# Two-layer fusion transformer: the first layer's norm, keys and values on 128 partitions

### What does this kernel compute?

```python
h = tok(x, w1, b1, w2, b2, pos_emb)                 # windows of 4x4 tokens, 8 heads
h = concatenate([h, txt], axis=1)                   # (4, 3168, 64)
h = h + attn0(layernorm(h), W_qkv, b_qkv, W_proj, b_proj)   # full attention, 4 heads of 16
h = h + ffn0(layernorm(h))                          # 6 experts, top 2
h = h + attn1(layernorm(h), Wqkv, bqkv, W0, b0)     # a diagonal of the attention, 8 heads of 64
h = h + ffn1(layernorm(h))                          # 8 experts, top 1
```

### Which lines change?

Each image's tokens are laid out in two halves, one on the lower 64 partitions, the other on the upper 64 with the text behind it (`WIDE` = 1600 columns, 13 pairs of tiles, the last of 64 columns). `turn`, `wk` and `wv` become block-diagonal 128x128 weights, so that one matmul treats two tiles; a step takes two pairs, 21 steps in all. Turning back is an ordinary matmul with the identity, into the upper or lower half of the lanes, in place of a transpose. The biases of keys and values are added by ScalarE and VectorE. The copy of the raw rows moves from VectorE to ScalarE. The rows' DRAM layout becomes partition-major. Rows and key parts have two buffers; one row buffer lies in the key tensor of the last image, whose rows of ones GpSimd sets later. Only the first list's queries are made between steps, at steps 14 and 15; their transfers are issued by GpSimd behind the first gather. The other queries come from unit 20 on.

```diff
+HALF_T = IMG // 2
+WIDE = HALF_T + TXT
+PAIRS = -(-WIDE // P)
+NV = 2 * PAIRS
+TAIL = WIDE - (PAIRS - 1) * P
...
-        h_rows = (dram("h_rows0", [N, 2 * C]), dram("h_rows1", [2 * N, 2 * C]))
+        h_rows = (dram("h_rows0", [P * NV, 2 * C]), dram("h_rows1", [2 * P * NV, 2 * C]))
         k_parts = (dram("k_parts0", [3 * C, N], BF16), dram("k_parts1", [2 * 3 * C, N], BF16))
-        rows_of = lambda k: h_rows[k > 0][(k > 0) * (k - 1) * N:][0:N]
+        rows_of = lambda k: h_rows[k > 0][(k > 0) * (k - 1) * P * NV:][0:P * NV].rearrange("(q v) c -> q v c", q=P)
...
+        flat_rows = lambda k: (Ks[:, ORDER[-1]].rearrange("p h n -> p (h n)").bitcast(F32) if k == 1 else rows_all)[:, 0:NV * 2 * C]
+        rows_k = lambda k: flat_rows(k).rearrange("p (v a c) -> p v a c", v=NV, a=2)
...
-        CK = [(k, s, t, min(3, NT - t), P if t + 3 < NT else min(P, N - t * P)) for k, s in enumerate(ORDER) for t in range(0, NT, 3)]
+        CK = [(k, s, j, min(2, PAIRS - j), P if j + 1 < PAIRS else TAIL) for k, s in enumerate(ORDER) for j in range(0, PAIRS, 2)]
         per, n_ck = len(CK) // NS, len(CK)
         HALF = per // 2
-        width = lambda i: min(3 * P, N - CK[i][2] * P)
+        HALF_C = 2 * HALF * P
+        FULL = (PAIRS - 1) * P
+        width = lambda i: CK[i][3] * P if CK[i][4] == P else TAIL
...
-        AT = {g: s for g, s in zip(range(groups_to[1]), (per + 6, per + 7, 2 * per + 6, 2 * per + 7))}
-        LATE = range(groups_to[1], n_qg)
-        late_unit = lambda n: 26 + 4 * n
+        AT = {0: 2 * per, 1: 2 * per + 1}
+        LATE = range(groups_to[0], n_qg)
+        late_unit = lambda n: 20 + 4 * n
...
-                for p, src in enumerate((h_rows[0], h_rows[1][0:N], h_rows[1], h_rows[1])):
+                for p, src in enumerate((h_rows[0], h_rows[1][0:P * NV], h_rows[1], h_rows[1])):
                     if p < NS:
                         rows_gone(pool, p)
                     for t in range(col0[p] // P, col0[p + 1] // P):
                         pool.indirect_dma_start(G[:, t].rearrange("p a c -> p (a c)"), None, src, bass.IndirectOffsetOnAxis(
                             ap=row_of[:, t:t + 1], axis=0)).then_inc(q_in[p], 16)
+                    if p == 0:
+                        queries_out(pool, 0)
+                        queries_stack(pool, 0)
+
+                pool.wait_ge(bw_done, 2 * per)
+                pool.memset(Ks[ROWS:P, ORDER[-1]], 1.0).then_inc(ones_ready, 1)
+                pool.wait_ge(ones_ready, 1)
...
-                        m = min(P, N - (t0 + t) * P)
-                        last = pe.matmul(pb[0:m, FW[i % 2], t * 2 * C:(t + 1) * 2 * C], hT[:, s, (t0 + t) * P:(t0 + t) * P + m], turn[:],
+                        last = pe.matmul(pb[0:m, FW[i % 2], t * 4 * C:(t + 1) * 4 * C], hT[:, s, (t0 + t) * P:(t0 + t) * P + m], turn[:],
...
-                        last = pe.transpose(pb[0:C, BW, t * P:t * P + m], rows[0:m, t0 + t, 1, :], ident[0:m, 0:m])
+                        j = t0 + t
+                        for u in range(2):
+                            last = pe.matmul(pb[u * C:u * C + C, BW, t * P:t * P + m], rows_k(k)[0:m, 2 * j + u, 1, :], ident[0:m, 0:m],
+                                             start=True, stop=True, tile_position=(0, u * C))
...
-                    pe.matmul(pb[C:P, KEY[i % 2], 0:w], wk[:], xT[:, i % 2, 0:w], start=True, stop=True, tile_position=(0, C)).then_inc(k_done, 1)
+                    pe.matmul(pb[:, KEY[i % 2], 0:w], wk[:], xT[:, i % 2, 0:w], start=True, stop=True).then_inc(k_done, 1)
                     wait(pe, v_ready, i)
-                    for t in range(n):
-                        last = pe.matmul(pb[0:m, VAL, t * C:(t + 1) * C], xT[:, i % 2, t * P:t * P + m], wv[:], start=True, stop=True)
+                    if m == P:
+                        for t in range(n):
+                            last = pe.matmul(pb[:, VAL, t * P:(t + 1) * P], xT[:, i % 2, t * P:(t + 1) * P], wv[:], start=True, stop=True)
+                    else:
+                        for lane, at, u in ((0, 0, 0), (TXT, 0, 1), (2 * TXT, TXT, 1)):
+                            last = pe.matmul(pb[lane:lane + TXT, VAL, 0:C], xT[:, i % 2, at:at + TXT], wv[:, u * C:u * C + C],
+                                             start=True, stop=True, tile_position=(0, lane))
...
+                def raw(i):
+                    k, s, t0, n, m = CK[i]
+                    if k >= 2:
+                        half = int(i % per >= HALF)
+                        act.wait_ge(rows_out[half], 16 * (k - 1))
+                    act.activation(rows_k(k)[0:m, 2 * t0:2 * (t0 + n), 0, :],
+                                   pb[0:m, FW[i % 2], 0:n * 4 * C].rearrange("p (v a c) -> p v a c", a=2, c=C)[:, :, 0, :],
+                                   ACT.Copy).then_inc(raw_ready, 1)
...
                     act.wait_ge(k_done, i + 1)
-                    if k:
-                        act.wait_ge(k_out[i % per >= HALF], 16 * k)
-                    act.activation(kparts[:, 0, t0 * P:t0 * P + w], pb[C:P, KEY[i % 2], 0:w], ACT.Copy).then_inc(p0_ready, 1)
+                    if k >= 2:
+                        act.wait_ge(k_out[i % per >= HALF], (32, 64)[i % per >= HALF] * (k - 1))
...
+    def both(w):
+        z = np.zeros((2, w.shape[0], 2, w.shape[1]), np.float32)
+        z[0, :, 0], z[1, :, 1] = w, w
+        return z.reshape(2 * w.shape[0], 2 * w.shape[1])
+    d["turn"] = both(np.concatenate([np.eye(C), np.eye(C) - 1 / C], 1).astype(np.float32))
...
+    d["wk"], d["bk"] = both(wq[C:2 * C].T), half(bq[C:2 * C, None])
+    d["wv"], d["bv"] = both(wq[2 * C:3 * C].T), np.broadcast_to(bq[2 * C:3 * C], (P, C))
```

More of the change, by code:

```diff
@@ L165, in _ @@
                 pe.wait_ge(first_in, 16 * FIRST)
-                pe.wait_ge(s_zeroed, 2)
+                pe.wait_ge(zeroed, 3)
                 def project(g):
                     wait(pe, kv_ready, g)
-                    rows = X[:, g * WS * SIDE:(g + 1) * WS * SIDE].rearrange("c (r w s) -> c w r s", r=WS, s=WS)
+                    b, r = divmod(g, WR)
+                    lane, at = r // HW * C, b * HALF_T + r % HW * WS * SIDE
+                    rows = X[lane:lane + C, at:at + WS * SIDE].rearrange("c (r w s) -> c w r s", r=WS, s=WS)
                     for s in range(3):
                         for half in range(2):
-                            last = pe.matmul(p_proj[half * C:half * C + C, s * HT:(s + 1) * HT], w1[C:P, s, :],
-                                             rows[:, half * HW:(half + 1) * HW], start=True, stop=True, tile_position=(C, half * C))
+                            last = pe.matmul(p_proj[half * C:half * C + C, s * HT:(s + 1) * HT], w1[lane:lane + C, s, :],
+                                             rows[:, half * HW:(half + 1) * HW], start=True, stop=True, tile_position=(lane, half * C))
                     last.then_inc(proj_done, 1)
@@ L362, in out @@
                     b, r = divmod(g, WR)
-                    rows = hT[:, b, r * WS * SIDE:(r + 1) * WS * SIDE].rearrange("c (r t w s) -> c t w r s", r=WS, t=2, s=WS)
+                    lane, at = r // HW * C, r % HW * WS * SIDE
+                    rows = hT[lane:lane + C, b, at:at + WS * SIDE].rearrange("c (r t w s) -> c t w r s", r=WS, t=2, s=WS)
                     for half in range(2):
@@ L488, in phase_t @@
         v_rows = dram("v_rows", [2 * P, NT * G0 * (D0 + 1)])
[L490 to L493, removed]
+        halves = XH[:, :].bitcast(BF16)
+        qparts = [halves[C:P, 2 * Q0[p]:2 * Q0[p] + 3 * n * P].rearrange("p (a n) -> p a n", a=3) for p, n in enumerate(TILES)]
+        kparts_of = lambda k: halves[:, 2 * KP0 + k % 2 * 3 * WIDE:2 * KP0 + (k % 2 + 1) * 3 * WIDE].rearrange("p (a n) -> p a n", a=3)
+        wq, wk, bk, wv, bv, turn, ident, row_of, k_row_of, v_row_of = (consts[n] for n in CONSTS)
         identh = sb("identh", [P, P], BF16)
-        rows = rows_all[:, 0:NT * 2 * C].rearrange("p (t a c) -> p t a c", t=NT, a=2)
-        sq = sb("sq", [P, 2, 3, C])
-        rest = sb("rest", [P, 2, QC])
+        flat_rows = lambda k: (Ks[:, ORDER[-1]].rearrange("p h n -> p (h n)").bitcast(F32) if k == 1 else rows_all)[:, 0:NV * 2 * C]
+        rows_k = lambda k: flat_rows(k).rearrange("p (v a c) -> p v a c", v=NV, a=2)
+        sq = sb("sq", [P, 2, 4, C])
+        rest = sb("rest", [P, 2, 2 * P])
         restq = sb("restq", [P, 2, QW])
-        stat = sb("stat", [P, 2, 3, 3])
-        xT = sb("xT", [C + 1, 2, QC])
+        stat = sb("stat", [P, 2, 3, 4])
+        xT = sb("xT", [P, 2, 2 * P])
         xTq = sb("xTq", [C + 1, 2, QW])
@@ L577, in rows_gone, with keys_gone, queries_out, queries_stack @@
             eng.wait_ge(rows_out[0], 16 * (k + 1))
-            eng.wait_ge(rows_out[1], 32 * (k + 1))
+            eng.wait_ge(rows_out[1], 16 * (k + 1))
+        def keys_gone(eng, k):
+            eng.wait_ge(k_out[0], 32 * (k + 1))
+            eng.wait_ge(k_out[1], 64 * (k + 1))
         def parts_gone(eng):
-            eng.wait_ge(q_out, 16 * len(TILES))
```

(80 more changed lines are left out.)

109 lines of the change are left out of this document (51 added, 58 removed).

### Where does the old version spend its time?

The page is one execution under the profiler, slowest core; times in us unless marked ns, Lnnn a source line. Parts: engine busy times, 40 slices in busy tenths (PEclk is TensorE's granted clock), DMA queues, the critical chain, the costliest instruction groups (busy, mean ns, idle before and its releaser), DMA issues. The chain is left out here.

```text
span 1706.5 us, 32719 instructions; the slowest of 8 cores (1669.0 to 1706.5 us)
## 1 busy us (share of the span) xinstructions
PE 1527.7 (90%) x9716; PEld 901.2 (53%) x9716; DVE 1214.9 (71%) x2268; ACT 997.3 (58%) x1942; POOL 450.7 (26%) x474
## 2 busy tenths in 40 slices
PE   4999989976999999999999689738999999999968
PEld 3777756531343433333334355337888888886412
DVE  6777644456898999888760344418989999999724
ACT  4555533422565665776776133215999999999430
POOL 5788701130001000000000242433434444440202
PEclk9999955555899999999999586857999999999658
DMA  6000005696502000000000000000000000000000
GB/s 69 2 3 2 3 19 95 124 162 108 98 2 79 2 1 2 2 1 1 2 2 1 15 1 6 12 19 1 1 1 1 1 1 1 1 1 1 1 0 10
DMA packets 49305, 36.46 MB, mean 21 GB/s; under 512 B 32397, under 2 KB 44400, under 8 KB 49073
## 3 DMA queue, kind: packets, MB, share of 16 engines
q1 hardware_dynamic: 46466, 28.44, 9.6%
q0 software_dynamic: 2352, 5.93, 1.6%
q10 hardware_dynamic: 320, 0.00, 0.0%
HBM read 21.39 MB, written 12.98 MB: 20 GB/s over the span
## 5 line engine op out<-in xcount | busy, mean ns | idle before, releaser
L944 DVE TENSOR_REDUCE t_mx<-t_ps 128x1 f32<-128x454 f32 (+1 forms) x721 | 416.9, 624 | 75.9 <-PE t_ps L756 53.7
L1058 ACT ACTIVATE rows<-t_ps 128x512 f32<-128x512 f32 (+5 forms) x500 | 328.1, 704 | 150.1 <-PE t_ps L772 144.6
L1596 DVE TENSOR_REDUCE nmx_all<-c_ps 128x1 f32<-128x912 f32 (+3 forms) x416 | 380.2, 975 | 31.1 <-PE c_ps L1515 30.4
L1684 ACT ACTIVATE c_ps<-c_ps,nmx_all 128x912 f32<-128x912 f32 (+3 forms) x416 | 372.2, 900 | 34.1 <-DVE nmx_all L1596 31.7
L1515 PE MATMUL c_ps<-c_stackq,c_stackk 128*128 128x456 f32 (+2 forms) x1456 | 361.2, 387 | 11.2 <-DVE c_stackk L1589 6.3
L1515 PEld LDWEIGHTS c_ps<-c_stackq,c_stackk 128*128 128x128 f32 (+1 forms) x1456 | 254.4, 189 | 84.0 <-issue 61.2
L756 PE MATMUL t_ps<-Ks,Qs 96*128 96x454 bf16 (+1 forms) x700 | 254.3, 379 | 27.2 <-issue 12.0
L772 PE MATMUL t_ps<-Qs,Ks 99*128 99x256 bf16 (+5 forms) x1000 | 220.5, 303 | 7.1 <-ACT rows L1058 4.3
L784 PE MATMUL t_ps<-rows,V 128*17 128x256 f32 (+5 forms) x2000 | 186.1, 442 | 0.7 <-ACT rows L1058 0.7
L756 PEld LDWEIGHTS t_ps<-Ks,Qs 96*128 96x128 bf16 x700 | 65.1, 98 | 185.5 <-issue 168.4
L772 PEld LDWEIGHTS t_ps<-Qs,Ks 99*128 99x128 bf16 (+1 forms) x1000 | 89.0, 99 | 100.3 <-issue 55.7
(11 more groups left out here) (244 smaller groups left out, 1914.4 us busy)
## 6 DMA issues: line engine op xcount, KB each, us to landing
Ks<-k_parts SPq DMA_DIRECT2D x18, 396.0 KB, 14.5
h_rows<-rows SPq DMA_DIRECT2D x6, 768.0 KB, 5.0
XH<-in_x SPq DMA_DIRECT2D x3, 729.0 KB, 10.4
k_parts<-XH SPq DMA_DIRECT2D x3, 612.0 KB
k_parts<-XH SPq DMA_DIRECT2D x3, 576.0 KB
v_rows<-V SPq DMA_DIRECT2D x2, 850.0 KB, 17.0
Qs<-q_parts SPq DMA_DIRECT2D x18, 80.0 KB, 2.7
Qs<-q_parts SPq DMA_DIRECT2D x6, 208.0 KB, 7.1
```

The lines of the kernel that those rows point to most:

```text
L944: dve.tensor_reduce(mx[:, t % 2, h, k:k + 1], pb[:, 5 + n % RING, 0:min(KU, N - k * KU)], AX.X, ALU.max, negate=True).then_inc(mu_free, 1)
L1058: act.activation(prob[0:m, s % 2, 2 * pair:2 * pair + 2, 0:w], pb[0:m, 2 * pair:2 * pair + 2, 0:w], ACT.Exp).then_inc(p_full, 1)
L1596: dve.tensor_reduce(nmx_all[0:w, G, n:n + 1], block_of(w, n % UT), AX.XY if len(places(n % UT)) == 2 else AX.X, ALU.max, negate=True).then ...
L1684: act.activation(scores, scores, ACT.Exp, bias=nmx_all[0:w, G, n:n + 1], accum_out=es_all[0:w, G, n:n + 1]).then_inc(exp_done, 1)
```

### What were the times without the change?

| | before |
|---|---|
| time, median of 3 (range) | 1702.04 us (1697.25 to 1725.89) |
| profiled execution | 1708.09 us, span 1706.5 us on the slowest core |
| spans of the 8 cores | 1669.0 to 1706.5 us |
| granted clock, mean of cores 0 to 3 and 4 to 7 | 0.859 to 0.866, and 0.866 to 0.872 |
| busy PE, DVE, ACT, POOL | 90%, 71%, 58%, 26% |

### What was expected?

TensorE at clock 0.50 was taken to bound the first layer's stretch: 36 to 41 us less at the old clock, and, at a little over one half, some 35 and about 10 us more. Forecast 1632 us, range 1600 to 1672.

### What happened to the run time?

Run time went down by 3.4%.

| | before | after |
|---|---|---|
| time, median (range) | 1713.97 us (1697.25 to 1749.61), 4 runs | 1643.08 us (1637.68 to 1741.84), 4 runs |
| ratio after to before | | 0.9657, 95% interval 0.9602 to 0.9711 |
| span of the profiled core | 1706.5 us | 1642.1 us |
| spans of the 8 cores | 1669.0 to 1706.5 us | 1613.6 to 1642.1 us |

Disturbed runs, the highest ones among them, are left out of the ratio. The kernel became faster by 3.4%, about 58 us. The two profiled executions lie 64.4 us apart (1708.09 and 1643.69 us).

A forecast was written before the change was run, and what follows sets the result against it.

The forecast's parts named there:

- Fewer TensorE microseconds for a tile: First layer's norm, keys and values: a four-tile step costs 5.3 us, as three tiles did; 36 to 41 us less.
- The turning back: In each new step: four ordinary matmuls in two column halves, overlapping well, about 1.1 us.
- the forward matmuls: In each new step, at the old clock: two forward matmuls of 256 columns, estimated at 2.1 us.
- the values: In each new step, at the old clock: two value matmuls of 128 columns, estimated at 1.1 us.
- the prediction's own terms, 3 x 0.55, 3 x 0.51, 1.54 and 0.85: Old three-tile step: forward and value matmuls 0.55 and 0.51 us each, key matmul 1.54, three transposes 0.85; given as 5.3.
- The clock: First layer's stretch: with all 128 rows used, it returns to full inside the stretch; chance a little over one half.
- A step at full clock: If the clock returns, the engines' chain holds a step at 3.2 us or so, some 35 us less again.
- the two parts of the forecast, 41 and 35: First layer's stretch: 36 to 41 us less at the old clock, some 35 us less again if the clock returns.
- The step that failed: Behind the first stretch: what that stretch loses should move the end nearly one for one.
- the first units: Units behind the steps, 72 us at 0.50: lose about 10 us if the clock returns.
- its case for the other side: Turning back does not overlap, clock stays down, first unit waits for queries behind busy transfers: 1740 us; slower 0.04.

### Why was the prediction right, and where it was off?

The prediction named 1632 us, 1600 to 1672; measured were 1643 us, 3.4% less than before.

The main cause is the TensorE time of the steps that make the first layer's norm, keys and values. Before, TensorE was busy in them almost without a gap at a granted clock of 0.50, and they lasted from 218 to 364 us. The block-diagonal weights put two tiles into one matmul: at the same clock a step of four tiles took 4.76 us where a step of three took 5.29 us. In a version of the kernel after that keeps every instruction but lets the forward, key and value matmuls span 64 rows, which leaves out the second half of each image's tokens and holds the clock at 0.50, the first matmul of the attention's scores came 43.9 us earlier than before the change. That is the new shapes, with everything else in the change but the clock. The other part is the clock, which in the kernel after is at full 11 us behind the first step on the slowest core: 20.5 us more at the first scores. Together 64.4 us, and nothing behind the first scores changed (491.2 and 491.3 us to the last product). These moments are medians over the 8 cores of one profiled execution each; the two executions themselves lie 64.4 us apart, the timed runs about 58.

*Fewer TensorE microseconds for a tile.* The prediction had 5.3 us for a step of four tiles, 100 us for the stretch, and 36 to 41 us less. Right, a little small: 4.76 us, and 43.9 us less. The turning back, now four plain matmuls in two column halves, took 1.05 us a step against 1.1 forecast; the forward matmuls (1.84 us from their start to the next group's) and the values (0.85 us) each took a quarter of a microsecond less than forecast. Most of the gain for a tile is in the values and the keys (0.28 and 0.23 us); the forward matmuls gave 0.06 and the turning back nothing. For the old step the 5.3 us are right, but the prediction's own terms, 3 x 0.55, 3 x 0.51, 1.54 and 0.85, add to 5.57: they are busy lengths, which overlap from group to group, and 0.55 and 0.51 are for a tile, of two records each.

*The clock.* The prediction gave a little over one half that full use of 128 rows brings it back within the stretch. It came back: from 235 to 250 us the clock was 1.00 on each of the 8 cores. That the rows matter was shown by a pair of kernels with equal values and instructions, both without the second half of the tokens: with 64 rows in the forward, key and value matmuls the clock stayed at 0.50 while TensorE was busy 60 of 60 us, with 128 rows, the upper half multiplying by zeros, it was at 1.00 from 235 to 250 us on all cores. Zero rows in keys and values alone of the kernel before, with its 64-row forward matmuls and its transposes between them, left it at 0.50. The Trainium skill, "TensorE: Matmul & The Clock Gate", section "What's actually happening", says of this that "activity releases the throttle" and that the gate goes by how busy the engine has been. What the clock did behind idle time agrees with it: it was 0.50 behind the wait of 16.1 us, and 0.72 behind a stop of 3.8 us. But in the kernel before TensorE was busy 38.98 of 40 us at 1.2 GHz, so here busy time in the profile did not suffice, and the measurement decides. The same page, section "LDWEIGHTS (loading the stationary operand)", holds that the row count does not change the time of a weight load; the trace agrees: at 0.50 the weight loads of the forward matmuls took 327 ns with 128 rows and 324 ns with 64.

*A step at full clock.* Forecast were 3.2 us, held by the chain between the engines; it was 2.5 us (231.54 to 234.06 us between forward matmuls on the slowest core), with TensorE still busy 9.8 of 10 us. So the chain was not the limit. The steps ended at 286 us instead of 364, 78 us earlier, where the two parts of the forecast, 41 and 35, add to 76. That agreement is partly luck: the steps were shorter than forecast, but the first ones, up to 230 us, ran at the low clock, and on the four cores of the slower die TensorE stood again near 250 us (1.9 to 3.8 us), which the forecast did not have.

*The step that failed* is what comes behind. The prediction let the first unit (the product of queries and keys that follows the steps) start at once, and the first units take 10 us less at the higher clock; a wait for the queries behind busy transfers stood only in its case for the other side. In fact TensorE stood for 16.1 us on the queries, the clock fell in that wait, and the stretch from the first unit to the first scores took 68.6 us after and 67.8 us before. The steps had become shorter but their transfers had not: 36.5 MB before and 37.0 MB after in the whole kernel, and the DMA engines' share, 0.65 between 268 and 350 us before on the core that is slowest after, rose to 1.00 and above from 270 to 320 us.

That these full engines slow the queries is shown by one hop, their way to DRAM, which GpSimd issues in the same way in three kernels. It took 8.6 to 11.0 us on the 8 cores of the kernel after. Where the steps last longer it took less: 3.5 to 3.7 us with the matmuls on 64 rows, and 3.4 to 3.7 us where each image's rows wait for those of the image before. Before the change, where SyncE issued it, the hop back followed within 3.2 us on the core that is slowest after. Making those queries three steps earlier moved the first scores by 0.5 us, as that hop then took 14.3 instead of 8.6 us on the core that is slowest after, and holding other transfers back as well moved them by 1.0 us the other way, as TensorE then waited 15.8 us for gathered rows of a later list. So the order of single transfers did not win the time back; that the sum of the bytes sets it fits all this, but no run moved fewer bytes. Nearly half of the clock's gain was lost here: 38.2 us less in the steps (last full value matmul 99.4 us behind the first forward with 64 rows, 61.2 us in the kernel after), 20.5 us less at the first scores.

The Trainium skill, "DMA: Bandwidth & Descriptors", section "Issuing engines are not separate DMA queues", says that transfers from different issuing engines share the same DMA engines; the queries' transfers, which the change moved to GpSimd, agree: beside transfers of SyncE their hop to DRAM took 8.6 us with the DMA engines at 0.97 (278 to 288 us), and 3.7 us in the version with 64 rows, with these at 0.55.

*The number.* With the clock back the prediction's parts add to 81 to 86 us less, about 1616 to 1621 us; without it to 36 to 41 us, about 1661 to 1666 us. The 1632 us lie between the two. The clock did come back, so by its own terms the time should have been some 25 us lower than the 1643 us measured. That the forecast is only 11 us off owes something to luck: the doubt about the clock stood in for a loss that the sum did not have.

*Two buffers.* The prediction had no term for them. They are needed at this speed: with each image's rows and keys waiting for those of the image before, TensorE stood 20.5 us, the first scores came 15.0 us later and the kernel took 1662.6 us.

How the units are stopped behind the first one stays open in part. On the slowest core after, VectorE and TensorE have a stop of 9.2 us from 315 to 324 us whose releaser this profile does not tell. The DMA engines were full up to 318 us and at 0.42 from 321 us on. The shorter stop near 250 us looks alike, with their share at 0.26, so full DMA engines alone do not explain it.

### What carries over to other kernels?

Where TensorE is the limit and its matmuls contract over 64 rows, put a second, independent tile on the other 64 rows through block-diagonal weights. It paid here because the zeros did not make the columns for a tile more: forward and value matmuls stream as many as before and the keys half as many, in fewer instructions. The wider matmuls also brought back the full clock. Before counting that gain to the end, add up the transfers that belong to the stretch: when compute is shortened and bytes are not, the wait can move behind the stretch, and an engine that idles there loses the clock again. Then issuing one transfer earlier helped little (0.5 us); whether fewer bytes would, no run here shows.

### What did the runs show of the hardware?

- A TensorE that the profile calls busy almost without a gap can stay at 1.2 GHz for over 100 us: 0.50 from 230 to 360 us with 128.6 of 130 us busy in the kernel before with padded keys and values, and 0.50 with 64 rows against 1.00 with 128 rows in otherwise equal kernels (102.8 and 80.0 us to the first unit). Zeros in the upper half of the weights did not matter.
- Two column halves of fp32 matmuls overlap: at full clock eight records of the turning back (128 moving columns, 64 weight columns each) start within 0.58 us, while four value records over the full width, with as many moving columns, take 0.44 us from start to start. The four turnings are busy for 0.66 us at full clock and 1.12 us at half.
- Half the moving columns did not make an fp32 matmul record faster: at 0.50 six value records of 64 columns took 1.47 us from start to start before (0.25 us each), four of 128 columns 0.85 us in the version after with 64 rows (0.21 us each).
- In the profile after, TensorE, VectorE and ScalarE stop almost entirely for 9.2 us, with no releaser that the profile tells, while the DMA engines' share is 0.77 in the mean; before, TensorE's units came 3.4 us apart for a stretch from 376 to 393 us, with that share at 1.00.
